# Attention on one core: the first part of a maximum read in place, the subtraction and the normalising product one group of maxima later

## What was changed

The first bf16 part is no longer written by a cast: it is the upper 16 bits of the f32 maximum's word, read in place by a view with a stride of two; the second part is written into the upper half of a second word. So the cast and its semaphore are gone. The subtraction stands behind the maxima of group 0 of the following step, and no longer ahead of them. Normalising is cut in two: the reciprocal stays ahead of the maxima of group 2, the product goes ahead of those of group 3. TensorE's order is as before.

```diff
--- before.py
+++ after.py
@@ -209,9 +209,11 @@
 
         b3_all = vbuf[:, 0:NE * D]
         assert NE * D <= v_words + 2 * KB * 4 * 32
-        mx = sb("mx", [P, 2, 2, 2, KB], F32)
-
-        mparts = sb("mparts", [P, 2, 2, 2, 2, KB], BF16)
+
+
+        mx = sb("mx", [P, 2, 2, 2, 2 * KB], F32)
+        mparts = mx[:, :, :, :, :].rearrange("p r s q n -> p (r s q n)").bitcast(BF16).rearrange(
+            "p (r s q n w) -> p r s q n w", r=2, s=2, q=2, w=2)[:, :, :, :, :, 1]
         mT = sb("mT", [8 * KB, 2, P], BF16)
         outT = sb("outT", [P, 2, T], F32)
         dT_b = sb("dT_b", [P, KC, T], F32)
@@ -278,7 +280,6 @@
         max_rows = [sem(f"max_rows{r}") for r in range(4)]
         s_ps = sem("s_ps")
         s_read = sem("s_read")
-        mx_step = sem("mx_step")
         mp_ready = sem("mp_ready")
         st_ps = sem("st_ps")
         max_ps = sem("max_ps")
@@ -900,16 +901,16 @@
                 t, c0, heads, w = A_GROUPS[g]
                 dve.wait_ge(s_ps, NG * (4 * i + r) + g + 1)
                 src = pairs_ps[g % 2][:, :, 0:w * heads].rearrange("p s (c n) -> p s c n", c=heads)
-                dve.tensor_reduce(mx[:, r % 2, :, c0:c0 + heads, t], src, X, ALU.max
+                top = mx[:, r % 2, :, 0, :].rearrange("p s (c t) -> p s c t", c=2)
+                dve.tensor_reduce(top[:, :, c0:c0 + heads, t], src, X, ALU.max
                                   ).then_inc(s_read, 1)
 
             def max_parts(i, r):
 
-                m, mp = mx[:, r % 2], mparts[:, r % 2]
+                mp = mparts[:, r % 2]
                 dve.wait_ge(s_read, NG * (4 * i + r + 1) + 2)
-                dve.tensor_copy(mp[:, :, 0], m).then_inc(mx_step, 1)
-                dve.wait_ge(mx_step, 4 * i + r + 1)
-                dve.tensor_tensor(mp[:, :, 1], m, mp[:, :, 0], ALU.subtract).then_inc(mp_ready, 1)
+                dve.tensor_tensor(mp[:, :, 1], mx[:, r % 2, :, 0, :], mp[:, :, 0], ALU.subtract
+                                  ).then_inc(mp_ready, 1)
 
             dve.sem_inc(s_read, 2)
             norm(0)
@@ -1019,10 +1020,13 @@
             assert s.n == RT_STEPS, s.n
 
 
-            def normalize(i, r):
+            def inverse_sums(i, r):
 
                 dve.wait_ge(turned_ps, 4 * i + r + 1)
                 dve.reciprocal(rsum[:, r % 2, :], turned[:, :, VD]).then_inc(at_step, 1)
+
+            def normalize(i, r):
+
                 rs = rsum[:, r % 2, :].unsqueeze(2).to_broadcast([P, 4 * KB, VD])
                 o = turned[:, :, 0:VD]
                 dve.wait_ge(at_step, 4 * i + r + 1)
@@ -1040,9 +1044,15 @@
                 i2, r2 = i + (r + 2) // 4, (r + 2) % 4
                 if not (tail and r == 3):
                     dve.wait_ge(max_ps, 4 * i + r + 1)
-                    max_parts(i1, r1)
+                    if tail and r == 2:
+                        max_parts(i1, r1)
                 for g in range(NG):
+
+                    if g == 1 and not (tail and r >= 2):
+                        max_parts(i1, r1)
                     if g == N_AT:
+                        inverse_sums(i, r)
+                    if g == N_AT + 1:
                         normalize(i, r)
                     if not (tail and r >= 2):
                         maxima(i2, r2, g)
@@ -1072,6 +1082,7 @@
 
             mean_squares(0, B - 1)
             norms(0)
+            inverse_sums(UNITS // 4, 0)
             normalize(UNITS // 4, 0)
             for b in range(1, B - 1):
                 norms(b)
@@ -1235,7 +1246,7 @@
             def turn_max(i, r):
 
                 pe.wait_ge(mp_ready, 4 * i + r + 1)
-                pe.transpose(max_out, mparts[:, r % 2].rearrange("p s q c t -> p (s q c t)"), identb[:, :]
+                pe.transpose(max_out, mparts[:, r % 2].rearrange("p s q n -> p (s q n)"), identb[:, :]
                              ).then_inc(max_ps, 1)
 
             def ranks():
```

## The computation

```python
def _causal_sdpa(q, k, v):
    scale = 1.0 / math.sqrt(q.shape[-1])
    scores = jnp.einsum('bhqd,bhkd->bhqk', q, k) * scale
    mask = jnp.tril(jnp.ones((Tq, Tq), dtype=bool))
    scores = jnp.where(mask, scores, -jnp.inf)
    probs = jax.nn.softmax(scores, axis=-1)
    return jnp.einsum('bhqk,bhkv->bhqv', probs, v)

xn = _layernorm(x)
q1, k1, q2, k2, v = jnp.split(xn @ Wqkv, [C, 2 * C, 3 * C, 4 * C], axis=-1)   # C = 128
A1 = _causal_sdpa(q1, k1, v)
A2 = _causal_sdpa(q2, k2, v)
diff = A1 - lam * A2
rms = jnp.sqrt(jnp.mean(diff * diff, axis=-1, keepdims=True) + EPS)
attn = ((1.0 - LAMBDA_INIT) * diff / rms) @ Wproj
out = x + attn + ffn(xn)          # 8 experts, 2 for each token
```

## Where the time went without the edit

| | |
|---|---|
| median of 3 runs | 668.21 us (667.21 to 669.2) |
| the profiled execution | 669.07 us, span 667.3 us |
| mean granted TensorE clock | 0.967 of full speed |
| busy, whole span | TensorE 89%, VectorE 61%, ScalarE 51%, GpSimd 49% |
| busy, 200 to 220 us (inside the attention) | TensorE 19.09 us of 20, VectorE 19.36, ScalarE 16.83, GpSimd 13.79 |
| maxima (line 903) | 192 reductions, 191.9 us |
| cast (line 910) | 32, 174 to 761 ns, median 482 |

### Profiler output for the unedited kernel

One profiled execution on the slowest core, in us unless ns is written; L12 is line 12 of the kernel. 1 busy time (PEld: TensorE's weight loads), 2 busy tenths in 40 slices (PEclk: granted clock), 3 DMA queues, 4 the chain that ended last, 5 costly groups with the idle time before them and its releaser, 6 DMA issues.

```text
span 667.3 us, 17477 instructions
## 1 busy us (share of the span) xinstructions
PE 597.2 (89%) x5531; PEld 429.2 (64%) x5532; DVE 403.9 (61%) x688; ACT 340.3 (51%) x861; POOL 325.1 (49%) x473
## 2 busy tenths in 40 slices
PE   0899569999999999999768999999999999999991
PEld 0455324444444444444247999999999999999990
DVE  4575879999999999999275333344333334433320
ACT  1333248888888888887811443333334333343430
POOL 5233127666776677666752143444344344433321
PEclk9999859999999999999969999999999999999997
DMA  6569733333332424233197022122212212222114
GB/s 200 173 206 298 248 94 96 81 97 98 99 111 64 123 77 126 80 101 96 34 340 264 17 33 38 31 39 41 38 31 33 38 31 39 39 39 31 24 24 141
DMA packets 56790, 63.73 MB, mean 95 GB/s; under 512 B 8248, under 2 KB 48904, under 8 KB 56608
## 3 DMA queue, kind: packets, MB, share of 16 engines
q1 hardware_dynamic: 46944, 52.71, 25.3%
q0 software_dynamic: 8736, 10.43, 9.6%
q10 hardware_dynamic: 1088, 0.32, 0.2%
HBM read 40.87 MB, written 24.32 MB: 98 GB/s over the span
## 4 chain that ended last, share of the span: by engine, by line
PE 65%; DVE 16%; issue 5%; DMA 5%; ACT 3%; SPq 2%; ACTq 1%; DVEq 1%; POOLq 0%; POOL 0%
PE pair L1326 31%; DVE mx L903 10%; PE bank L1348 10%; PE bank L1222 6%; PE bank L1210 4%; PE pair L1159 3%; PE bank L1179 3%; PE pair L1306 2%; ACT shared L785 2%; PE bank L1231 2%; PE pair L1165 1%; DMA wproj_sb<-in_L_attn_Wproj 1%; PE bank L1319 1%; DMA k_stack<-big 1%; DMA sums<-d_all,token_i 1%
## 5 line engine op out<-in xcount | busy, mean ns | idle before, releaser
L785 ACT ACTIVATE shared<-bank 128x512 f32<-128x512 f32 (+2 forms) x384 | 180.6, 522 | 31.3 <-PE bank L1210 27.4
L903 DVE TENSOR_REDUCE mx<-pair 128x4 f32<-128x512 f32 (+2 forms) x192 | 191.9, 1041 | 5.8 <-PE pair L1165 3.5
L833 ACT ACTIVATE d_all<-pair,b12T 128x128 f32<-128x128 f32 x312 | 88.9, 368 | 151.1 <-PE pair L1326 151.1
L1326 PE MATMUL pair<-d_all,x_all 128*128 128x128 f32 x1248 | 145.7, 275 | 0.6 <-ACT d_all L833 0.6
L1326 PEld LDWEIGHTS pair<-d_all,x_all 128*128 128x128 f32 x1248 | 142.4, 192 | 0.9 <-ACT d_all L833 0.8
L693 POOL DMA_INDIRECT sums<-d_all,token_i x39 | 62.2, 1594 | 156.7 <-DVE d_all L1100 99.4
L644 POOL TENSOR_SCALAR_AFFINE_SELECT shared<-shared 128x512 f32<-128x512 f32 x128 | 81.1, 633 | 59.0 <-ACT shared L785 54.6
L1222 PE MATMUL bank<-shared,vbuf 128*32 128x512 f32 (+3 forms) x1024 | 89.9, 445 | 1.9 <-DVE a L1035 0.2
L1100 DVE SCALAR_TENSOR_TENSOR d_all<-vbuf,slot_sb,d_all 128x256 f32<-128x256 f32 x39 | 18.9, 485 | 119.7 <-ACT d_all L840 119.7
L1159 PE MATMUL pair<-big 48*128 48x384 bf16 (+3 forms) x512 | 68.6, 306 | 9.6 <-DVE mx L903 5.9
L1348 PE MATMUL bank<-shared,d_all 128*128 x312 | 73.7, 380 | 1.4 <-ACT d_all L833 1.4
(11 more groups left out here) (155 smaller groups left out, 660.4 us busy)
## 6 DMA issues: line engine op xcount, KB each, us to landing
big<-in_L_ffn_W SPq DMA_DIRECT2D x20, 512.0 KB, 3.7
big<-q_stack SPq DMA_DIRECT2D x64, 96.0 KB, 2.4
big<-k_stack SPq DMA_DIRECT2D x64, 96.0 KB, 2.4
shared<-in_L_ffn_W SPq DMA_DIRECT2D x8, 512.0 KB, 7.6
q_stack<-big SPq DMA_DIRECT2D x8, 384.0 KB, 3.3
k_stack<-big SPq DMA_DIRECT2D x8, 384.0 KB, 3.4
x_all<-in_L_attn_x SPq DMA_DIRECT2D x4, 512.0 KB, 9.0
q_stack<-big SPq DMA_DIRECT2D x8, 256.0 KB, 3.3
```

The source lines that it names most:

```text
L785: act.activation(pt[kb][:, 2 * h + c0:2 * h + c0 + heads, :], src, ACT.Exp, scale=SCALE).then_inc(exp_done, 1)
L833: ins = act.activation(hT[layer][:, q, c, :], bank[2 * layer + q][:, c * P:(c + 1) * P], ACT.Gelu, bias=b12T[:, bass.ds((layer * NE + e) * ...
L903: dve.tensor_reduce(mx[:, r % 2, :, c0:c0 + heads, t], src, X, ALU.max).then_inc(s_read, 1)
L1326: mm = pe.matmul(o[:, c * P:(c + 1) * P], w[:, k * H + c * P:k * H + (c + 1) * P], rows[:, k, :], start=(k == 0), stop=(k == chunks - 1))
```

## Forecast, written ahead of the run

A ring of hand-overs between TensorE and VectorE was taken to bind the attention loop. Subtraction and maximum 2 add 1.12 us, less slack and the cast's return: 0.95 us a step; 30 x 0.95 = 28.5 on 668.2, 696.5 us (685 to 702).

## On the chip

The edit cost 3.1% of the run time.

The kernel with the change took 688.84 us, median of 6 runs (687.65 to 692.63), the kernel before 668.16 us beside it (667.21 to 670.07): 20.7 us slower, ratio 1.031, 95% interval 1.029 to 1.034. The profiled execution took 690.63 us, its span 688.9 us.

What follows compares the result with a forecast made beforehand.

Steps and rivals of the forecast that it cites:

- ring of hand-overs: Attention loop: group 0 scores, maxima 0 and 1, reciprocal, product, first value matmuls, TensorE's order to next group 0; grows 0.95 us a step.
- The strongest way to the other side: Attention loop: VectorE, 97% busy, sets the pace; 30 x 0.4 = 12 us gained, 656 us; faster by over 0.3%: 0.06.
- lengthen a step by 0.95 us: Net growth of each attention step with maxima, 30 of 32 steps, giving 28.5 us on 668.2.
- The maxima of group 2: Maximum 2, now between reciprocal and product, adds 0.95 us to the stretch from group 0's scores to the value matmuls.
- The slack of 0.23 us: Between the product's end and the value matmuls' start; about 0.1 us of the 0.23 may absorb added work.
- The subtraction was put in at 0.17 us: The subtraction, now after maximum 0, adds 0.17 us to the stretch from group 0's scores to the value matmuls.
- The later turn: The turn of the maxima comes about 0.5 us later, but ahead of the value matmuls, inside the same delay.
- Taking the cast away: VectorE around group 0's scores: buys nothing in the step shown, gives some 0.2 us back in the other half.
- TensorE's part from the value matmuls to the next group 0: TensorE's work from the value matmuls to the next scores, forecast unchanged, so the ring grows by the whole delay.
- rounding up: Step total: 1.12 us added, about 0.1 absorbed, some 0.2 back in half the steps; taken as 0.95 us.
- The sum of 28.5 us: Whole attention loop: 30 steps with maxima x 0.95 us = 28.5 us, on 668.2 us.

## Looking back

### Why the prediction was right, and which of its terms were off

**The main cause.** The first value matmuls of each step may start only when VectorE's normalising product is done. The change puts the maxima of group 2 ahead of that product, and the subtraction and a later turn of the maxima ahead of those; so TensorE waits, the next scores come later, and VectorE waits for them. The forecast was 696.5 us (685 to 702) by this ring of hand-overs; 688.84 us were measured, against 668.16 us before. The proof is in the runs that move one thing: with the subtraction put back and the product left late the kernel took 679.6 us, with the product put back and the subtraction left late 676.5 us, with both put back 666.2 us, and the kernel before with nothing but the product moved 684.3 us, against 668.4 us. So, from the 666.2 us of the kernel that only lost its cast, the late product costs 13.4 us, the late subtraction 10.3 us, and both 22.6 us.

**Busy time was the wrong measure, as forecast.** The strongest way to the other side was that VectorE, 97% busy, sets the pace, so that every cast taken away is worth its 0.48 us. It fell: without the cast, and all else in its old place, VectorE was busy for 7.9 us less and 2.2 us were won, not 12. And with the product alone moved VectorE was busy for 4.7 us less (399.2 against 403.9), and the kernel took 15.9 us longer.

**The sum, term by term.** The change was forecast to lengthen a step by 0.95 us; in the traces two neighbouring steps went from 15.04 us (224.22 to 239.26) to 16.51 us (222.53 to 239.04), that is 0.73 us a step, and 30 x 0.73 = 22 us, beside 20.7 measured. The profile of each kernel gives the stretch from the end of group 0's scores to the value matmuls, for two neighbouring steps:

| kernel | that stretch, us | two steps, us | median, us |
|---|---|---|---|
| before | 2.78, 2.98 | 15.04 | 668.4 |
| cast gone, both early | 2.78, 2.76 | 14.81 | 666.2 |
| cast gone, product late | 3.46, 3.30 | 15.82 | 679.6 |
| cast gone, subtraction late | 3.12, 3.39 | 15.58 | 676.5 |
| the change | 3.66, 3.79 | 16.51 | 688.8 |

- The maxima of group 2 were put in at their full 0.95 us. They cost 0.68 and 0.54 us (3.46 - 2.78, 3.30 - 2.76). The product used to start 0.28 to 0.39 us after the reciprocal whose result it waits for; with the maxima between them it starts 0.98 us after it. The maxima start in the gap of that wait, 0.17 us after the reciprocal does, and the product starts 0.81 us after the maxima, although they are 0.90 us long. This is the largest mis-sized term.
- The slack of 0.23 us between product and value matmuls, of which 0.1 us was to absorb something, does not exist. The value matmuls start 0.22 to 0.24 us after the end of the product in the steps that multiply by lambda too and 0.13 to 0.14 us in the others, where the product is late, in the kernel before, and with both put back. So the product released them before the change as well, and 0.23 us is the hand-over itself.
- The subtraction was put in at 0.17 us. With the turn of the maxima that it delays it costs 0.20 and 0.49 us once the product is late (3.66 - 3.46, 3.79 - 3.30), 9.3 us over the whole kernel (688.8 against 679.6). Between the maxima of groups 0 and 1 it takes 0.08 us in one kind of step and 0.36 us in the other, where it is 0.44 us long because GpSimd works beside it.
- The later turn was said to hide inside the product's delay. That is only partly so. TensorE waits for the subtraction before it turns the maxima, and the scores of group 2 stand behind the turn: they end at 229.06 us, VectorE starts their maxima at 229.11 us, and from the reciprocal to the product it is 1.10 and 1.09 us instead of 0.98. So some 0.1 us of each step is the turn's. On the other way, through ScalarE, it hides: the turned maxima are copied ahead of the exponents, and the transposed group ahead of the value matmuls waits 0.34 us for these, but the value matmuls then wait another 0.47 and 0.32 us for the product. With the product early this way holds them, and the kernel takes 676.5 us and not 666.2 us.
- Taking the cast away was to give 0.2 us back in half of the steps. It does about that (2.98 to 2.76), for another reason than thought, since the wait for GpSimd passes to the subtraction (below).
- TensorE's part from the value matmuls to the next group 0 was called unchanged. It became 0.1 us shorter on average (4.69 and 4.59 us before, 4.49 and 4.57 us after): group 5's scores had waited for the maxima of group 3, and in the longer ring these are done in time.

The terms err both ways. A step was given 0.34 us too much for the maxima of group 2, 0.11 us too much for TensorE's part and 0.03 us by rounding up; 0.18 us too little for the subtraction with its turn and 0.1 us too little for the slack that is none. Together that is 0.2 us a step, or 6 us. The sum of 28.5 us was 8 us too high. The ring and the late product were foreseen; that the errors cancel in part is luck.

**The clock.** In the changed kernel's profiled execution the granted clock falls twice between 100 and 300 us, to 0.91 on average over 20 us each time; in the other five profiles it stays at 1.00 there. It is not the cause. The two steps of the table lie where the changed kernel's clock is 1.00 too, and they are 1.47 us longer than before (16.51 against 15.04), which gives 22 of the 24.1 us by which the loop grew. And four of the six executions had a mean granted clock of 0.968 to 0.971 and took 687.65 to 689.65 us, while the kernel before at 0.965 to 0.972 took 667.7 to 670.7 us. Each dip lengthens the step in which it falls to 9.85 us, where nearly all others take 8.2 to 8.4 us, so the two cost some 3 us of the profiled execution, which is 2 us above the median.

### What to carry to other kernels

Where two engines are both above 90% busy, look for the ring of hand-overs between them before counting busy time: taking work away from a place where an engine waits for its partner anyway is worth next to nothing (2.2 us here), and moving a short operation that the partner waits for behind a long one costs the long one, less the gaps that it fills. Order each engine by who waits for a result. When an operation is taken out between two others, check whether its length was its own or a wait for another engine: then its successor inherits it.

### What the runs showed of the hardware

**Small operations of VectorE beside GpSimd.** The cast of 128 x 16 values took 174 ns or up to 761 ns, and the subtraction of the same size 168 to 774 ns, by what GpSimd did. In the kernel that only lost its cast the subtraction starts at 234.29 us, 0.03 us after a two-input operation of GpSimd (234.26 + 0.74 = 235.00), and ends at 235.04. In the kernel before with the product late the cast started ahead of GpSimd's operation and took 0.17 us, and the subtraction, begun in its course, took 0.64 us and ended at 230.49; here is GpSimd:

```profile
229.72 0.73 POOL L616 TENSOR_TENSOR d_all<-a 128x256 f32 x1
```

229.72 + 0.73 = 230.45 us. In both cases VectorE's operation ends 0.04 us after GpSimd's, whichever operation it is. The maxima, which read PSUM, kept their 0.69 to 1.22 us beside the same GpSimd work. By the Trainium skill, page SBUF — State Buffer, section Who interferes with whom, a VectorE instruction with two SBUF inputs contends with a GpSimd instruction that reads SBUF, and a cast can when it runs in a two-port mode, in which whoever issues first gets the shared ports for its whole instruction. The traces agree in which operation waits and until when: the subtraction reads two inputs from SBUF, and when it starts in the course of GpSimd's operation it ends 0.04 us after it. No run was made without GpSimd's operation.

**The granted clock.** Windows of the changed kernel, 5 us each (length, busy us of PE, PEld, DVE, ACT, POOL, then the clock, the DMA share and GB/s):

```profile
165.00:170.00 5.00, 4.41 (x61) 2.21 (x61) 4.38 (x6) 3.74 (x9) 3.81 (x7) 1.00 0.44 126
170.00:175.00 5.00, 4.34 (x40) 1.44 (x36) 2.88 (x5) 2.76 (x7) 1.69 (x3) 0.66 0.36 97
```

The clock stood at its upper level of 2.4 GHz, TensorE was busy for 4.41 of the 5 us before, and then it fell to 1.2 GHz for about two thirds of the next 5 us (0.66 on average). Why it fell there, and between 100 and 300 us in no profile of the kernels that took 676 to 684 us, was not tested.
